# h by DMA transposes of 16-bit halves, kept where the output is built, and three score buffers

**Profiler page.** How to read it: one execution, slowest core, us unless ns; L and a number is a source line. 1 busy time by engine, 2 the same in 40 slices (tenths; PEclk the granted TensorE clock), 3 DMA queues, 4 the chain that set the end, 5 groups by cost and what they waited for, 6 DMA issues and landing times.

```text
span 204.8 us, 4110 instructions
## 1 busy us (share of the span) xinstructions
PE 197.1 (96%) x1384; PEld 162.4 (79%) x1384; DVE 132.1 (64%) x462; ACT 122.3 (60%) x216; POOL 24.8 (12%) x43
## 2 busy tenths in 40 slices
PE   7899999998899999999999999999999999999991
PEld 3899999984469879879779779789789589756651
DVE  1454444447547467958968868868868615569894
ACT  3454333335776179489488487586584798279530
POOL 2000000001401040050050040130220200020000
PEclk9999999999999999999999999999999999999997
DMA  5563530000000301202102103003003000004336
GB/s 151 122 145 64 122 78 2 0 0 2 2 3 11 66 3 38 39 2 48 32 3 56 22 0 77 0 0 77 0 3 77 0 5 0 0 0 149 121 125 207
DMA packets 26214, 9.48 MB, mean 46 GB/s; under 512 B 19128, under 2 KB 26136, under 8 KB 26200
## 3 DMA queue, kind: packets, MB, share of 16 engines
q1 hardware_dynamic: 25510, 8.64, 18.1%
q10 hardware_dynamic: 690, 0.65, 1.0%
HBM read 3.48 MB, written 3.06 MB: 32 GB/s over the span
## 4 chain that ended last, share of the span: by engine, by line
PE 91%; DVE 4%; issue 2%; ACT 1%; POOL 0%; DVEq 0%; ACTq 0%
PE bank L529 32%; PE bank L399 16%; PE bank L512 8%; PE bank L513 8%; PE bank L514 7%; PE bank L561 4%; PE bank L352 2%; PE bank L548 2%; PE bank L549 2%; PE bank L482 2%; PE bank L491 1%; PE bank L369 1%; PE bank L374 1%; PE bank L614 1%; DVE r L1120 1%
## 5 line engine op out<-in xcount | busy, mean ns | idle before, releaser
L529 PE MATMUL bank<-z,e 128*128 128x129 f32 (+1 forms) x576 | 67.1, 276 | 0.0
L529 PEld LDWEIGHTS bank<-z,e 128*128 128x128 f32 (+1 forms) x576 | 66.3, 190 | 0.9
L727 ACT ACTIVATE e<-bank,shift_c 128x746 f32<-128x746 f32 x48 | 42.4, 882 | 31.1 <-PE bank L514 29.9
L513 PE MATMUL bank<-zt 128*128 128x373 f16 x96 | 30.9, 322 | 0.1
L514 PE MATMUL bank<-zt 128*128 128x373 f16 x96 | 30.9, 322 | 0.0
L512 PE MATMUL bank<-zt 128*128 128x373 f16 x94 | 30.3, 323 | 0.1
L778 ACT ACTIVATE g<-bank,fc_bias 128x374 f32<-128x374 f32 x32 | 15.7, 575 | 11.0 <-PE bank L549 11.0
L338 POOL TENSOR_TENSOR ln_rstd<-ln_var,minus_half 128x6 f32<-128x6 f32 x8 | 10.6, 1322 | 91.2 <-DVE ln_mean L951 91.2
L685 ACT ACTIVATE y<-bank,bias_c 128x373 f32 (+1 forms) x16 | 9.1, 572 | 20.0 <-PE bank L399 20.0
L742 ACT ACTIVATE n<-h,ln_off,ln_rstd 128x128 f32<-128x128 f32 x48 | 19.8, 482 | 0.0
L857 DVE BATCH_NORM_STATS2 bn<-y (+1 forms) x16 | 8.8, 549 | 17.1 <-ACT y L685 17.1
(11 more groups left out here) (139 smaller groups left out, 292.7 us busy)
## 6 DMA issues: line engine op xcount, KB each, us to landing
out<-r SPq DMA_DIRECT2D x7, 256.0 KB
xin<-in_x SPq DMA_DIRECT2D x8, 160.0 KB
out<-r SPq DMA_DIRECT2D x7, 117.0 KB
xin<-in_x SPq DMA_DIRECT2D x8, 74.4 KB
xin<-in_x SPq DMA_DIRECT2D x16, 32.0 KB
fc_rows<-in_L_ffn_fc_w SPq DMA_DIRECT2D x1, 256.0 KB, 3.2
out<-r ACTq DMA_DIRECT2D x1, 256.0 KB
xin<-in_x SPq DMA_DIRECT2D x8, 29.2 KB
```

The lines of the kernel that those rows point to most:

```text
L513: nc.tensor.matmul(dst, w_hi_z, zt[:, par, 1, 0:NP], start=False, stop=False)
L529: last = nc.tensor.matmul(o_ps[:, par, j * (C + 1):(j + 1) * (C + 1)], e[0:rows, k, tile_cols(i):tile_cols(i) + P], z[zu][0:rows, k, :], s ...
L727: nc.scalar.activation(e[:, i, 0:T].rearrange("p (a n) -> p a n", a=2), s_ps[:, i % 2, :, 0:NP], ACT.Exp, bias=shift_c[:, :]).then_inc(e_o ...
```

**Old kernel.**

| what | value |
|---|---|
| time, median of 3 runs | 206.58 us (206.56 to 206.87) |
| the profiled execution: its time, and its span | 206.69 us, 204.8 us |
| busy: PE, PEld, DVE, ACT, POOL | 197.1, 162.4, 132.1, 122.3, 24.8 us |
| chain that ended last | PE 91%, DVE 4%, issue 2%, ACT 1% |
| granted TensorE clock, mean over the span | 0.994 |
| stretch 99.00 to 113.85 us, attention of one middle sequence: PE, DVE, ACT, POOL busy | 14.85, 11.86, 10.54, 2.64 us |
| one score matmul in the chain of waits, and a tile of six | 0.16 us, 0.95 us |

**Computes.**

```python
def _L0_tok_ref(x, W, b, gamma, beta):        # x: (8, 750, 80); 5 neighbouring frames of 80 make 400
    g = x[:, idx, :].reshape(B, 746, 400)
    y = jax.nn.relu(jnp.einsum('blk,ok->blo', g, W) + b)          # (8, 746, 128)
    mean, var = jnp.mean(y, axis=(0, 1)), jnp.var(y, axis=(0, 1))
    return (y - mean) * jax.lax.rsqrt(var + EPS) * gamma + beta

def _L0_attn_ref(x):
    weights = jax.nn.softmax(jnp.einsum('btk,bsk->bts', x, x), axis=2)
    return jnp.einsum('bts,bsk->btk', weights, x)

def reference(x, ...):
    h = _L0_tok_ref(x, L0_tok_W, L0_tok_b, L0_tok_gamma, L0_tok_beta)
    h = h + _L0_attn_ref(_layernorm(h, axis=-1))
    h = h + _L0_ffn_ref(_layernorm(h, axis=-1), ...)   # Haar band, interpolation, 128 -> 512 -> 64, gelu, Haar back
    return h
```

**Patch.** For sequences 3 to 7, h is no longer transposed by TensorE. ScalarE normalises y of sequence k+2 into two planes (even and odd frames), copies the low and the high 16 bits of every number as unsigned integers into two arrays, the SyncE queue transposes each by DMA, and GpSimd writes the two results back interleaved, as 32-bit numbers. ScalarE does this in attention(k-2), and in attention(0) for k = 1 and 2; the transposes of k are issued after the two of z of sequence k, and GpSimd joins them in attention(k). h is kept in r, where the output is later built, for all sequences. Sequences 1 and 2 still go through TensorE. From attention(2) on, the scores take three PSUM buffers in turn, and the transposes of ll are moved behind the first attended tile; ScalarE copies ll behind the second normalisation, which is no longer taken in two parts. The loops of ScalarE over the middle sequences are unrolled.

```diff
@@ -102,7 +103,9 @@
 
         h_ch = sb("h_ch", [C, TPAD])
-        h = [sb(f"h{u}", [P, NT, C]) for u in range(2)]
+        h_pl = sb("h_pl", [C, 2, NB * P])
+        h_halves = sb("h_halves", [C, 2, NT * P], U16)
+        ht_halves = sb("ht_halves", [P, 2, NT, C], U16)
         z = [sb(f"z{u}", [P, NT, C + 1]) for u in range(2)]
         z_split = sb("z_split", [P, 2, 2, NB, C], FP16)
@@ -126,6 +129,14 @@
         r = sb("r", [P, B, NB, 2, C])
 
+        def h(b, i):
+
+            return r[:, b, i % NB, i // NB, :]
+
+        def h_all(b):
+            return r[:, b, :, :, :].rearrange("p j t c -> p t j c")
+
+
         g = [sb(f"g{u}", [P, KC, NPE]) for u in range(2)]
         u_sb = [sb(f"u_sb{u}", [P, NB * P]) for u in range(2)]
@@ -140,7 +151,7 @@
         xa_ps, xb_ps = bank67[:, 0, 0:NPX], bank67[0:SPAN * PB, 1, 0:NP]
         y_ps = bank45
-        s_ps = bank03.rearrange("p (u a) n -> p u a n", u=2)
+        s_bufs = [bank03[:, 0:2, 0:NP], bank03[:, 2:4, 0:NP], bank67[:, :, 0:NP]]
         o_ps = bank45
         h_ps = bank67.rearrange("p a n -> p (a n)")[:, 0:NT * C].rearrange("p (t c) -> p t c", c=C)
@@ -206,6 +217,8 @@
         z_hi_ok, z_split_ok = sem("z_hi_ok"), sem("z_split_ok")
         zt_in = sem("zt_in")
+        h_pl_ok, h_halves_ok = sem("h_pl_ok"), sem("h_halves_ok")
+        ht_in, h_merged = sem("ht_in"), sem("h_merged")
         z_tr = sem("z_tr")
         zt_hi_ok, zt_lo_ok = sem("zt_hi_ok"), sem("zt_lo_ok")
@@ -277,6 +290,13 @@
                                            z_split[:, par, :, :, :].rearrange("p h j c -> p (h j c)"))\
                       .then_inc(zt_in, 16)
+                k = b
+                if k <= B - 3:
+                    for half in range(2):
+                        sp.wait_ge(h_halves_ok, 2 * k - 1 + half)
+                        if k > 1:
+                            sp.wait_ge(h_merged, k - 1)
+                        sp.dma_start_transpose(ht_halves[:, half, :, :], h_halves[:, half, :]).then_inc(ht_in, 16)
 
             def store_blocks(b):
@@ -332,6 +352,15 @@
                 .then_inc(fold_ok, 1)
 
+            def merge_h(k):
+
+                pool.wait_ge(ht_in, 32 * k)
+                pairs = h_all(k + 2).bitcast(U16).rearrange("p t j (c two) -> p t j c two", two=2)
+                for half in range(2):
+                    last = pool.tensor_copy(pairs[:, :, :, :, half],
+                                            ht_halves[:, half, :, :].rearrange("p (t j) c -> p t j c", t=2))
+                last.then_inc(h_merged, 1)
+
             for b in range(B + 1):
                 if b > 0:
@@ -341,6 +370,8 @@
                     pool.tensor_tensor(ln_rstd[:, NT:], ln_var[:, NT:], minus_half[:, 0:NT], ALU.pow)\
                         .then_inc(rstd1_ok, 1)
+                if 0 < b and b + 2 < B:
+                    merge_h(b)
 
 
@@ -475,8 +506,6 @@
                     pe.wait_ge(h_ch_ok, b + NB)
                     pe.wait_ge(h_ok, b)
-                    if not (isinstance(b, int) and b < 3):
-                        pe.wait_ge(ll_t_ok, b - 1)
                 for i in range(lo, hi):
                     at = tile_cols(i)
@@ -484,8 +513,6 @@
             def transpose_ll(b, dst):
                 pe.wait_ge(ll_lo_ok, b + 1)
-                if dst is ll_ps and not (isinstance(b, int) and b == B - 2):
-                    pe.wait_ge(h_ok, b + 3)
                 for j in range(NB):
                     rows = min(P, NPE - P * j)
@@ -496,18 +523,24 @@
 
                 par_i, at = i // NB, (i % NB) * P
-                if not (isinstance(b, int) and b == 0 and i < 2):
+                triple = not (isinstance(b, int) and b < 2)
+                if not triple and not (b == 0 and i < 2):
                     pe.wait_ge(e_ok, NT * b + i - 1)
+                if triple and i >= 3:
+                    pe.wait_ge(e_ok, NT * b + i - 2)
+                if triple and i == 2:
+                    pe.wait_ge(h_ok, 3)
+                    pe.wait_ge(ll_t_ok, b - 1)
                 ahead = isinstance(b, int) and b == 0 and i == 0
                 if ahead:
                     pe.wait_ge(zt0_odd_ok, 1)
                     for par in range(2):
-                        nc.tensor.matmul(s_ps[:, 0, par, 0:NP], zt[:, 0, 0, 0:P], zt[:, par, 0, 0:NP],
+                        nc.tensor.matmul(s_bufs[0][:, par, :], zt[:, 0, 0, 0:P], zt[:, par, 0, 0:NP],
                                          start=True, stop=False)
                     pe.wait_ge(zt_lo_ok, 1)
                 w_hi_z, w_lo_z = zt[:, par_i, 0, at:at + P], zt[:, par_i, 1, at:at + P]
                 for par in range(2):
-                    dst = s_ps[:, i % 2, par, 0:NP]
+                    dst = s_bufs[i % 3 if triple else i % 2][:, par, :]
                     if not ahead:
                         nc.tensor.matmul(dst, w_hi_z, zt[:, par, 0, 0:NP], start=True, stop=False)
@@ -567,19 +600,20 @@
                 else:
                     pe.wait_ge(zt_in, 32 * b)
+                through_pe = isinstance(b, int) and b < 2
                 scores(b, 0)
-                if not (isinstance(b, int) and b < 2):
-                    transpose_ll(b - 2, ll_ps)
                 scores(b, 1)
                 scores(b, 2)
-                if not last:
+                if through_pe:
                     transpose_h(b + 1, 0, H_SPLIT)
                 scores(b, 3)
-                if not last:
+                if through_pe:
                     transpose_h(b + 1, H_SPLIT, NT)
                 scores(b, 4)
                 scores(b, 5)
                 attend(b, u, 0)
+                if not through_pe:
+                    transpose_ll(b - 2, ll_ps)
                 attend(b, u, 1)
                 if last:
@@ -712,11 +746,25 @@
                                      bias=bn_shift[:, :], scale=bn_scale[:, :]).then_inc(h_ch_ok, 1)
 
-            def copy_h(b, u):
+            def normalise_halves(k):
+
+                if k > 1:
+                    act.wait_ge(h_halves_ok, 2 * k - 2)
+                for par in range(2):
+                    at = (k + 2) * T + par * NP
+                    last = nc.scalar.activation(h_pl[:, par, :], y[:, at:at + NB * P], ACT.Identity,
+                                                bias=bn_shift[:, :], scale=bn_scale[:, :])
+                last.then_inc(h_pl_ok, 1)
+                act.wait_ge(h_pl_ok, k)
+                if k > 1:
+                    act.wait_ge(ht_in, 32 * (k - 1))
+                pairs = h_pl[:, :, :].rearrange("c a n -> c (a n)").bitcast(U16).rearrange("c (n two) -> c n two", two=2)
+                for half in range(2):
+                    nc.scalar.activation(h_halves[:, half, :], pairs[:, :, half], ACT.Copy).then_inc(h_halves_ok, 1)
+
+            def copy_h(b):
                 act.wait_ge(z_ok, 2 * b)
-                if not (isinstance(b, int) and b < 2):
-                    act.wait_ge(h2_ok, 2 * b - 2)
-                nc.scalar.activation(h[u][:, :, :], h_ps, ACT.Copy).then_inc(h_ok, 1)
+                nc.scalar.activation(h_all(b), h_ps.rearrange("p (t j) c -> p t j c", t=2), ACT.Copy).then_inc(h_ok, 1)
 
             def exponentials(b, i):
@@ -724,7 +772,7 @@
                 if i == 0 and not (isinstance(b, int) and b == 0):
                     act.wait_ge(o_mm, 2 * b)
-                nc.scalar.activation(e[:, i, 0:T].rearrange("p (a n) -> p a n", a=2), s_ps[:, i % 2, :, 0:NP],
+                nc.scalar.activation(e[:, i, 0:T].rearrange("p (a n) -> p a n", a=2), s_bufs[i % 3 if b >= 2 else i % 2],
                                      ACT.Exp, bias=shift_c[:, :]).then_inc(e_ok, 1)
 
@@ -751,19 +799,20 @@
                 for i in range(NT):
                     exponentials(b, i)
-                    if i == 0 and not (isinstance(b, int) and b < 2):
-                        copy_ll(b - 2, ll_ps)
-                if not first:
-                    second_norm(b - 1, 0, NB)
                 if not last:
                     split_hi(b + 1, 1 - u, 0)
                     split_hi(b + 1, 1 - u, 1)
                 if not first:
-                    second_norm(b - 1, NB, NT)
-                if not last:
-                    copy_h(b + 1, 1 - u)
-                if not last and not (isinstance(b, int) and b == B - 2):
-                    normalise_channels(b + 2)
+                    second_norm(b - 1)
+                if b >= 2:
+                    copy_ll(b - 2, ll_ps)
+                if b < 2:
+                    copy_h(b + 1)
+                if b == 0:
+                    normalise_channels(2)
+                    normalise_halves(1)
+                if b + 4 < B:
+                    normalise_halves(b + 2)
                 if last:
                     gelu(0, 0)
@@ -786,17 +835,17 @@
                                          bias=bn_shift[:, :], scale=bn_scale[:, :]).then_inc(h_ch_ok, 1)
                 act.wait_ge(st0_ok, NB)
```

(41 more changed lines are left out.)

**After the run.** Run time went up by 6.1%.

| | time (median) | ratio to before |
|---|---|---|
| before | 206.73 us | |
| changed kernel | 219.81 us (218.31 to 220.41) | 1.0611, 95% interval 1.0547 to 1.0675 |

The change makes the kernel slower by 13.1 us; the profiled execution took 219.68 us, its span is 217.7 us. These are lines of the page of the changed kernel: span, busy time, TensorE and its clock in 40 slices, and the chain that ended last.

What follows compares the result with a forecast made beforehand. TensorE was taken as the chain, with ScalarE's planes, halves and wait for the previous halves' transposes delaying the next exponentials. Losses 4.0 + 3.2 + 0.7 less 2.3 returned gave +5.6 us: 212.2 us, range 208.0 to 217.0.

Steps and rivals of the forecast that it cites:

- what TensorE's six transposes of h had cost: TensorE in attention(2) to (6): six transposes of h, 0.44 + 0.22 us a sequence, taken out; at most 3.3 us.
- forecast loss 4.0 us: Attention(0): ScalarE's planes and halves end at 74.7, where the next exponential began at 70.73; 4.0 us lost.
- forecast loss 3.2: Attention(1): late z transposes, then the halves' wait and copies, make 17.9 us against 14.7; 3.2 us lost.
- forecast loss 0.7: Attention(2) and (3): the same wait for halves' transposes makes periods of about 15.2 for 14.85 us; 0.7 together.
- forecast 2.3 us returned: Attention(4) to (6): without the wait for halves' transposes, they give back 1.1 + 0.6 + 0.6 us.
- the other side: Earlier z and shorter copies fit halves into ScalarE's idle 4 us; most of 3.3 us gained, 204.0 us; faster 0.13.

**Why the prediction was wrong.**

The direction was right (slower, 0.84), the size was not: +13.1 us (219.8) where +5.6 (212.2) was forecast and 217 was the upper bound. The forecast added up how much later each first exponential would come. It lost time where ScalarE makes the planes and halves ahead of the next sequence's exponentials and waits for the previous halves' DMA transposes, and it gave back what TensorE's six transposes of h had cost.

The step that failed is the one that gave time back: it took it that nothing but this wait would hold the later sequences. The main cause of the outcome is a round that the prediction never followed: statistics of h2 (the attended h), statistics of h, power on GpSimd, z, its split, the second normalisation on ScalarE, the band ll, the residual sum in r, and the next h2, with VectorE's steps in program order. It took 14.8 us in the kernel before, level with TensorE's 14.85, of which 0.6 us were waits for TensorE; after the change it took 16.5 us with no such wait. With ScalarE's wait for the halves removed, the kernel still took 215.5 us, 8.6 more than the kernel before on the same chip, and 6.4 of them were lost from attention(2) to (6), where TensorE waited up to 2.1 us a sequence for z. By the first exponential of attention(7) the changed kernel is 13.4 us late where 5.6 was forecast; 9.2 of them were lost in attention(0) and (1), on the path that the forecast did follow and priced at 7.2. Of the 7.8 us between, the round has 5.0 (2.3 in attention(2) and (3), 2.7 in attention(4) to (6)), a low TensorE clock in attention(1) 2.3, and the start 0.7, less 0.3 in attention(0).

- **Attention(0), forecast loss 4.0 us, measured 3.7.** The mechanism held: ScalarE makes the planes and halves of two sequences ahead of the next exponential, and waited 2.15 us for the previous DMA transposes. The DMA transposes were as read (2.8 us to landing); the two copies of 768 elements took 1.58 us, not 2.0, and the two planes 1.30, not 1.0.
- **Attention(1), forecast loss 3.2, measured 5.5: the low clock was left out.** The late exponentials left TensorE waiting 3.7 us, its granted clock fell to half, and its next 5.4 us ran slow. With 16 filler matmuls in the gap the clock stayed at 1.00 there, attention(1) took 17.8 us for 20.3, and the kernel took 217.0 us, 2.8 less. Those 17.8 us are what the forecast had added up (17.9), so its terms held and the clock was missing. With a second buffer for the halves TensorE's wait was 1.6 us, the clock did not fall, and attention(1) took 14.7 us as before.
- **Attention(2) and (3), forecast loss 0.7, measured 3.0, and put down to the wrong thing.** The forecast had the wait for the halves' transposes as the limit, at 15.2 us a sequence, for which it shows no working. ScalarE did wait for them, 2.9 us a sequence, but with that wait gone (two buffers) VectorE's statistics still came 16.5 us apart. Each of the two parts that lengthen the round, undone alone, gave about as much back as the second buffer: with the normalisation in two parts again the kernel took 215.3 us, with the joining of halves held until z was split 214.9. About 1 us of each is no merit of the edit: the low clock in attention(1) was shorter in these profiled executions.
- **Attention(4) to (6), forecast 2.3 us returned, measured 0.4 lost: the failed step is "free of it, give back".** TensorE's six transposes, 0.66 us a sequence, are gone, and where nothing else held it a sequence did take 14.20 us from first exponential to first exponential (with the normalisation in two parts, attention(6); with the later joining, attention(5)) for 14.85. But at 16.3 to 16.5 us the round, not TensorE, set the pace of z: it used up the time by which z had been ahead of the late exponentials, so the periods stayed at 14.8 to 15.1. With either part of the round undone these three sequences did give back 2.0 us of the 2.3. The clock fell once more in attention(4), but the filler run, where it did not, took the same 44.9 us for the three.
- **The start, 0.7 us, is open, and not shown to be the change's.** The first exponential is already 0.73 us later in the changed trace; the nine start-up matmuls took 4.02 us for 3.77, and ahead of it the change only sends ScalarE's copies of the first h to r. The kernel before with its second normalisation whole, whose start is untouched, had the same 4.02 us and its first exponential 1.49 us later than the kernel before, so the start of a profiled execution can be later by more than this without the change.

What lengthened the round, part by part: the second normalisation was moved whole behind the split of z, 2.4 us in the round and not 1.2. That alone made the kernel before slower by 2.1 us (209.2 beside 207.2). And z, made from SBUF while GpSimd joined the halves, took 2.94 us for six tiles; from PSUM, in the kernel before, it had taken 2.0, and from SBUF with the joining held back it took 1.63. So the round gained 1.2 and 0.9 us and 0.2 in small steps, and lost the 0.6 us of waits for TensorE. With three edits together (two buffers of halves, the normalisation in two parts, later joining) the kernel took 209.3 us, ratio 1.0106: of the 13.1 us 10.5 come back. By its trace what is left is attention(0), 1.6 us, the start, 0.8, and attention(1) to (6), 0.7, with a round of 15.1 us, in which the copies now slow the making of the band. No run takes back the third score buffer, the later transposes of ll or the unrolled loops alone.

The parts do not add up, because they lie in two loops that run side by side. Removing the DMA wait alone returned 4.35 us, though the waits sum to 11.1: the round took up the rest. The way in which the forecast said it might end on the other side, halves that fit into ScalarE's idle time, did happen with two buffers from attention(1) on, and the gain still did not come.

On the joining, the Trainium skill's page "SBUF — State Buffer", section "Who interferes with whom", says that whoever of GpSimd and a VectorE instruction in a 2-port mode, which tensor_scalar can enter, issues first holds their shared pair of ports for the whole instruction. By the same section a VectorE instruction with two SBUF inputs contends with a GpSimd instruction that reads SBUF, and one with at most one SBUF input, outside those modes, does not. This case's traces agree, though none shows the mode in which z was made: z from SBUF went from 1.63 to 2.94 us, q (two SBUF inputs) from 0.56 to 0.95 and ll from 0.36 to 1.04 beside the copies, while z read from PSUM in attention(1) took 2.01 us beside them, as in the kernel before without them.

**What to carry to other kernels.**

When TensorE is the whole chain, look for rounds of the other engines that are nearly as long before taking work off TensorE: follow one line (here the statistics of h2) from one start to the next, through everything that program order puts between, and list the waits for TensorE in it: in this kernel they were its slack, 0.6 us of 14.8. An order of work that looks harmless on an engine with idle time (a normalisation in two parts) can be what keeps such a round short. Work moved to an idle engine has to be placed in time against what it conflicts with.

**What the runs showed of the hardware.**

- Two interleaving GpSimd copies of 768 16-bit elements take 2.0 us together, and slow VectorE beside them: single z tiles of 128x128 from SBUF went up to 1.12 us, where the median is 0.34; z from PSUM was not touched (0.41 us a tile).
- TensorE's granted clock fell from 1.00 to 0.50 within a gap of 3.7 us and was back at 1.00 after 5.4 us of work. Shorter gaps had no fixed effect: in the changed kernel gaps of 2.0 and 1.9 us left it at 1.00, and one of 2.1 us, at 127 to 129 us, was followed by another fall (0.90 over 125.9 to 142.4). With two buffers of halves gaps of 1.9 and 2.1 us left it at 1.00, and the next, of 2.1 us, was followed by a fall (0.54 over 135.7 to 138). In the profiled execution with filler matmuls gaps of 2.2, 1.8, 2.1 and 2.1 us left it at 1.00; in the other three executions of that kernel the mean clock was 0.979 to 0.987, and they were no slower (216.4 to 217.4 us beside 217.3).
- ScalarE takes the 16-bit halves out of 32-bit numbers at 0.84 us a copy of 768 elements (two in a row take 1.58 us), less than the normalisation of the 757 elements of h_ch, 32-bit numbers (1.01 us).
